# A second attention's value product turned round: values stationary in 32 columns, softmax sums from ScalarE's accumulator

### What does this kernel compute?

```python
q = (x @ Wq + bq).reshape(b, s, H, HD)
k = (x @ Wk + bk).reshape(b, s, H, HD)
v = (x @ Wv + bv).reshape(b, s, H, HD)
scores = einsum('bqhd,bkhd->bhqk', q, k) / sqrt(HD)
attn = softmax(scores, axis=-1)
o = einsum('bhqk,bkhd->bqhd', attn, v).reshape(b, s, d) @ Wo + bo
h = layernorm(x + o, ln1_g, ln1_b)
```

### What does the change do?

The value product is turned round. The values become the stationary operand: for each pair of heads a 32-column block, one head's 16 columns filled and the other's zero, so that four blocks stand side by side in TensorE's columns and two rounds add up in PSUM. The turned exponentials move, 108 columns each. The result then already has features on partitions, and the turn of the result and its copy on ScalarE go away. The sums come from the accumulator output of the eight exponentials. VectorE inverts them, GpSimd spreads the inverses over 16 columns per head, TensorE turns that to features by tokens, VectorE copies it to SBUF and multiplies the product with it. The bias of the values is folded into that of the output projection once, ahead of the loop.

```diff
-    v17 = pair("v17", [G, HEADS, HD + 1])
+    vz = pair("vz", [G, HEADS // 2, 4, HD])
 ...
-               ("q", 3, "q_copied")],
-        "MM": [("x2", 2, "x2_copied"), ("highway2", 1, "gate2_done"), ("pv", 5, "on_done"), ("y", 2, "h3_done"),
-               ("o", 5, "oT_copied_")],
+        "MM": [("x2", 2, "x2_copied"), ("highway2", 1, "gate2_done"), ("y", 2, "h3_done")],
-        "T": [("probs", 4, "pT_copied_")],
+        "T": [("pv", 5, "oT_made"), ("probs", 4, "pT_copied_")],
 ...
+        def spread(t):                                       # GpSimd
+            done(pool, "inv_done", t)
+            reused(pool, "rsT_done", t)
+            nc.gpsimd.tensor_tensor(rs[t.par][:, :, :], over(inv[t.par][:, :], 2, HD, [G, HEADS, HD]),
+                                    over(V("ones", 0, HD, rows_=G), 1, HEADS, [G, HEADS, HD]), ALU.mult).then_inc(s["rs_done"], 1)
 ...
         def attend(t):                                       # TensorE
             done(pe, "pT_copied_", t)
             done(pe, "v_copied", t)
+            done(pe, "rs_done", t)
             bank_read(pe, "pv", t)
-            for h in range(HEADS):
-                b, at = h // HALF, h % HALF * FOUR
-                mm = nc.tensor.matmul(T[0:G, b, at:at + FOUR], pT[t.par][:, h, :],
-                                      v17[t.par][:, b * HALF:(b + 1) * HALF, :].rearrange("p h d -> p (h d)"),
-                                      start=True, stop=True)
+            nc.tensor.transpose(T[:, 1, 0:G], rs[t.par][:, :, :].rearrange("p h d -> p (h d)"), Wident[0:G, 0:G])\
+              .then_inc(s["rsT_done"], 1)
+            for r in range(2):
+                for q in range(HALF):
+                    mm = nc.tensor.matmul(T[q * PAIR:(q + 1) * PAIR, 0, 0:G],
+                                          vz[t.par][:, q, 2 * r:2 * r + 2, :].rearrange("p k d -> p (k d)"),
+                                          pT[t.par][:, 2 * q + r, :], start=(r == 0), stop=(r == 1))
             mm.then_inc(s["pv_done_"], 1)
 ...
-            (project("v", x4T, "Wv", "x4T_copied", "v_done"), 4), (turn_o, 5), (turn_probs, 4)],
+            (project("v", x4T, "Wv", "x4T_copied", "v_done"), 4), (turn_probs, 4)],
 ...
         def exponentials(t):                                 # ScalarE
             done(act, "less_done", t)
             reused(act, "pT_done_", t)
+            reused(act, "inv_done", t)
             for h in range(HEADS):
                 e = nc.scalar.activation(ex[t.par][:, h, :], S[0:G, h // HALF, (h % HALF) * G:(h % HALF + 1) * G],
-                                         ACT.Exp, bias=less[t.par][:, h:h + 1])
+                                         ACT.Exp, bias=less[t.par][:, h:h + 1], accum_out=esum[t.par][:, h:h + 1])
             e.then_inc(s["ex_done"], 1)
 ...
-            (values, 4), (copy(oT, AT["o"][:, 0:G], "oT_done_", "wo_done", "oT_copied_", bias=col("bv1")), 5),
+            (values, 4),
 ...
         def reciprocals(t):                                  # VectorE
-            done(dve, "pv_done_", t)
-            nc.vector.reciprocal(rs[t.par][:, :].rearrange("p (b h) -> p b h", b=2), o[:, :, :, HD])\
-              .then_inc(s["rs_done"], 1)
+            done(dve, "ex_done", t)
+            reused(dve, "rs_done", t)
+            nc.vector.reciprocal(inv[t.par][:, :], esum[t.par][:, :]).then_inc(s["inv_done"], 1)
+
+        def keep_rs(t):
+            done(dve, "rsT_done", t)
+            nc.vector.tensor_copy(rsT[:, :], T[:, 1, 0:G]).then_inc(s["rsT_copied"], 1)
 
         def divide(t):
-            done(dve, "rs_done", t)
-            reused(dve, "oT_done_", t)
-            nc.vector.tensor_tensor(on[t.par][:, :, :].rearrange("p (b h) d -> p b h d", b=2), o[:, :, :, 0:HD],
-                                    over(rs[t.par][:, :].rearrange("p (b h) -> p b h", b=2), 3, HD, [G, 2, HALF, HD]),
-                                    ALU.mult).then_inc(s["on_done"], 1)
+            done(dve, "pv_done_", t)
+            done(dve, "rsT_copied", t)
+            reused(dve, "wo_done", t)
+            nc.vector.tensor_tensor(oT[t.par][:, :], T[:, 0, 0:G], rsT[:, :], ALU.mult).then_inc(s["oT_made"], 1)
 ...
-            (gate_sums, 3), (gate_reciprocals, 3), ...
+            (reciprocals, 6), (gate_sums, 3), (gate_reciprocals, 3), ...
-            (first_part, 3), (mix, 3), (reciprocals, 6), (divide, 6), ...
+            (first_part, 3), (mix, 3), (keep_rs, 6), (divide, 6), ...
```

More of the change, by code:

```diff
@@ L716, in block1 @@
     ROWS = HALF * HD
-    FOUR = HALF * (HD + 1)
+    PAIR = 2 * HD
     member = sb("member", [P, G], BF16)
@@ L749, in block1 @@
     xb = pair("xb", [G, P])
-    v17 = pair("v17", [G, HEADS, HD + 1])
+    vz = pair("vz", [G, HEADS // 2, 4, HD])
+    bvb = sb("bvb", [P, G])
+    bo2 = sb("bo2", [G, P])
     less = pair("less_", [G, HEADS])
@@ L753, in block1 @@
     pT = pair("pT_", [G, HEADS, G])
-    rs = pair("rs_", [G, HEADS])
-    on = pair("on_", [G, HEADS, HD])
+    rs = pair("rs_", [G, HEADS, HD])
+    esum = pair("esum_", [G, HEADS])
+    inv = pair("inv_", [G, HEADS])
+    rsT = sb("rsT_", [P, G])
     oT = pair("oT_", [P, G])
@@ L765, in block1 @@
              "rstd4_done mv5_done ve5_done rstd5_done x4_done xb_done x4T_done x4T_copied q_done_ q_copied k_done k_copied "
-             "kb_done v_done v_copied s_done less_done ex_done pT_done_ pT_copied_ pv_done_ rs_done on_done "
-             "oT_done_ oT_copied_ wo_done y5_done nb_done nT_done tT_copied logits_done logits_kept "
+             "kb_done v_done v_copied s_done less_done ex_done pT_done_ pT_copied_ pv_done_ inv_done rs_done rsT_done rsT_copied bv_spread bo_moved bo_made "
+             "oT_made wo_done y5_done nb_done nT_done tT_copied logits_done logits_kept "
              "routed1 less_found1 expo_done1 hot_ready1 ranks_done1 slots_done1").split()
@@ L847, in _ @@
         nc.gpsimd.memset(eps[:, :], EPS).then_inc(s["consts"], 1)
-        nc.gpsimd.memset(v17[0][:, :, :], 1.0).then_inc(s["consts"], 1)
-        nc.gpsimd.memset(v17[1][:, :, :], 1.0).then_inc(s["consts"], 1)
+        nc.gpsimd.memset(vz[0][:, :, :, :], 0.0).then_inc(s["consts"], 1)
+        nc.gpsimd.memset(vz[1][:, :, :, :], 0.0).then_inc(s["consts"], 1)
         pool.wait_ge(s["consts"], 5)
@@ L882, in add_bo @@
             after(pool, xb_kept[t.par], 16 * t.half)
-            nc.gpsimd.tensor_tensor(xb[t.par][:, :], x4[t.par][:, :], row("bo", G), ALU.add).then_inc(s["xb_done"], 1)
+            if isinstance(t.n, int) and t.n == 0:
+                pool.wait_ge(s["bo_made"], 1)
+            nc.gpsimd.tensor_tensor(xb[t.par][:, :], x4[t.par][:, :], bo2[:, :], ALU.add).then_inc(s["xb_done"], 1)
+        def spread(t):
[3 more added lines that the diff above has]
+                                    over(V("ones", 0, HD, rows_=G), 1, HEADS, [G, HEADS, HD]), ALU.mult).then_inc(s["rs_done"], 1)
         def send_row(g):
@@ L916, in _ @@
             (keys, 5), (differ(2, relu2, x1T, mix2, "x2_done"), 3), (root(0, mv0, ve0, rstd0, "x0_done"), 1),
-            (root(5, mv5, ve5, rstd5, "nb_done"), 8), (send_first(0), 8), (root(4, mv4, ve4, rstd4, "x4_done"), 4),
+            (root(5, mv5, ve5, rstd5, "nb_done"), 8), (send_first(0), 8), (root(4, mv4, ve4, rstd4, "x4_done"), 4), (spread, 6),
             (differ(1, relu1, x0T, mix1, "x1_done"), 2), (add_bo, 5), (send_first(1), 8), (send_second, 8)],
@@ L931, in _ @@
         pe.wait_ge(s["consts"], 7)
+        pe.wait_ge(s["bv_spread"], 1)
+        nc.tensor.matmul(S[0:G, 0, 0:P], bvb[:, :], V("Wo"), start=True, stop=True).then_inc(s["bo_moved"], 1)
         def highway(k, xin, x_name):
@@ L980, in turn_gp @@
             nc.tensor.transpose(AT["gp"][0:G, 0:G], gp[t.par][:, :], Wident[0:G, 0:G]).then_inc(s["gpT_done"], 1)
[L982 to L986, removed]
         def logits(t):
@@ L1055, in _ @@
             (highway(0, x0T, "x0T_copied"), 1), (turn("x2", x2T, "x2_done", "x2t_done", P), 2),
-            (project("out", oT, "Wo", "oT_copied_", "wo_done"), 6), (turn_gp, 2), (scores, 4),
+            (project("out", oT, "Wo", "oT_made", "wo_done"), 6), (turn_gp, 2), (scores, 4),
             (turn("x4", x4, "x4_done", "x4T_done"), 3), (gather, 2), (project_turned("k", "Wk", "k_done"), 3),
@@ L1145, in values @@
             reused(act, "pv_done_", t)
-            nc.scalar.activation(v17[t.par][:, :, 0:HD], AT["v"][0:G, 0:P].rearrange("p (h d) -> p h d", h=HEADS),
-                                 ACT.Identity).then_inc(s["v_copied"], 1)
+            nc.scalar.activation(vz[t.par][:, :, 0:4:3, :],
+                                 AT["v"][0:G, 0:P].rearrange("p (q r d) -> p q r d", q=HALF, r=2), ACT.Identity).then_inc(s["v_copied"], 1)
         pipeline(act, [
@@ L1178, in _ @@
         nc.vector.tensor_scalar(bq_scaled[:, :], col("bq1"), SCALE, None, ALU.mult).then_inc(s["halves"], 1)
+        nc.vector.tensor_copy(bvb[:, :], col("bv1").broadcast_to([P, G])).then_inc(s["bv_spread"], 1)
         dve.wait_ge(s["consts"], 7)
```

(23 more changed lines are left out.)

### What does the profiler show before the change?

The page is one execution under the profiler, slowest core; times in us unless marked ns, Lnnn a source line. Parts: engine busy times, 40 slices in busy tenths (PEclk is TensorE's granted clock), DMA queues, the critical chain, the costliest instruction groups (busy, mean ns, idle before and its releaser), DMA issues. The chain is left out here.

```text
span 479.4 us, 12116 instructions
## 1 busy us (share of the span) xinstructions
PE 397.1 (83%) x3006; PEld 318.0 (66%) x3007; DVE 283.9 (59%) x1037; ACT 307.7 (64%) x1018; POOL 195.3 (41%) x378
## 2 busy tenths in 40 slices
PE   4869899999865178899999999999899882399992
PEld 4646666676634156678878778878677772399992
DVE  2345655766655335577887787887577545145551
ACT  1456567777752034688888889889588742167771
POOL 1414434333321222345445446445556546034443
PEclk9989899999975555899999999999899965599997
DMA  5566656655440497335435434500111112133331
GB/s 188 171 194 165 222 168 169 194 175 177 116 139 18 134 408 273 111 114 184 151 121 184 152 113 157 185 15 17 30 39 37 42 41 73 42 79 89 98 85 40
DMA packets 46732, 61.22 MB, mean 128 GB/s; under 512 B 23144, under 2 KB 39356, under 8 KB 45664
## 3 DMA queue, kind: packets, MB, share of 16 engines
q1 hardware_dynamic: 41392, 47.98, 32.0%
q10 hardware_dynamic: 2592, 7.08, 4.7%
q0 software_dynamic: 2704, 5.65, 4.0%
HBM read 43.70 MB, written 34.54 MB: 163 GB/s over the span
## 5 line engine op out<-in xcount | busy, mean ns | idle before, releaser
L518 ACT ACTIVATE ex<-s,less 128x64 f32<-128x64 f32 x144 | 36.3, 336 | 16.6 <-DVE less L682 15.5
L1082 ACT ACTIVATE ex<-bank,less 108x108 f32<-108x108 f32 x176 | 44.5, 361 | 0.9 <-DVE less L1381 0.9
L859 POOL TENSOR_TENSOR rstd<-ve,pow_col 108x1 f32<-108x1 f32 x66 | 39.5, 598 | 5.2
L1470 POOL DMA_INDIRECT out<-res,to x25 | 24.0, 962 | 42.6 <-DVE res L1593 41.7
L412 PE MATMUL bank<-w,patch 128*128 128x128 f32 x216 | 32.1, 305 | 9.1 <-DMA patch<-patches 6.8
L1007 PE MATMUL bank<-v,pT 108*108 108x68 f32 x352 | 38.8, 265 | 0.4 <-ACT pT L1107 0.4
L1553 ACT ACTIVATE hT<-bank,first_w 128x128 f32<-128x128 f32 x100 | 28.6, 369 | 14.6 <-PE bank L1520 14.6
L1007 PEld LDWEIGHTS bank<-v,pT 108*108 108x108 f32 x352 | 36.7, 181 | 1.2 <-ACT pT L1107 0.7
L412 PEld LDWEIGHTS bank<-w,patch 128*128 128x128 f32 x216 | 28.8, 213 | 9.9 <-DMA w<-weights 5.4
L676 DVE TENSOR_TENSOR s<-bank,bs 128x512 f32<-128x512 f32 x18 | 12.4, 691 | 38.7 <-DMA bs<-bd_dram 38.7
L856 POOL TENSOR_TENSOR ve<-mv,eps_ 108x1 f32<-108x1 f32 x66 | 13.1, 198 | 53.5 <-DVE mv L1262 53.4
(11 more groups left out here) (215 smaller groups left out, 1183.1 us busy)
## 6 DMA issues: line engine op xcount, KB each, us to landing
sorted_dram<-empty SPq DMA_DIRECT2D x16, 1217.4 KB, 6.0
bd_dram<-bd SPq DMA_DIRECT2D x18, 508.0 KB, 2.9
patch<-patches ACTq DMA_DIRECT2D x18, 384.0 KB, 3.3
bs<-bd_dram SPq DMA_DIRECT2D x36, 128.0 KB, 3.2
W_sb<-W SPq DMA_DIRECT2D x1, 2064.0 KB, 12.5
W_sb<-W SPq DMA_DIRECT2D x1, 2048.0 KB, 13.7
rest<-sorted_dram SPq DMA_DIRECT2D x25, 65.0 KB, 1.9
nt<-sorted_dram SPq DMA_DIRECT2D x25, 64.0 KB
```

Source lines behind the costliest of these rows:

```text
L518: e = nc.scalar.activation(ex[t.par][:, h * IMAGES:(h + 1) * IMAGES], s1[t.par][:, h, :], ACT.Exp, bias=less[t.par][:, h:h + 1])
L859: nc.gpsimd.tensor_tensor(rstd[t.par][:, :], ve[t.par][:, :], pow_col[0:G, :], ALU.pow)\
L1082: e = nc.scalar.activation(ex[t.par][:, h, :], S[0:G, h // HALF, (h % HALF) * G:(h % HALF + 1) * G], ACT.Exp, bias=less[t.par][:, h:h + 1])
L1470: pool.indirect_dma_start(out=out, out_offset=bass.IndirectOffsetOnAxis(ap=to[t.par][:, 0:1], axis=0), in_=res[t.par][:, :], in_offset=Non ...
```

### What were the times without the change?

| | |
|---|---|
| time, median of 3 | 481.41 us (476.63 to 482.63) |
| the profiled execution | 481.16 us, span 479.4 us |
| TensorE busy (matmul), whole span | 397.1 us, 83% |
| ScalarE | 307.7 us, 64% |
| VectorE | 283.9 us, 59% |
| GpSimd | 195.3 us, 41% |

### Faster or slower?

New time over old: 1.062, so slower.

The kernel after takes 513.12 us (median of 4, 508.09 to 516.48), the kernel before 482.02 us beside it: a ratio of 1.062 (95% interval 1.056 to 1.068), slower. The profiled execution took 508.09 us, with a span of 506.3 us.

A forecast was written before the change was run, and what follows sets the result against it. TensorE bounds the step now (8.81 of 8.95 us); after the change a second loop does: 8.5 + 0.64 us of reads = 9.14 us, over some 20 steps about 4 us more, so 484 us (469 to 498).

The forecast's parts named there:

- the loop: Middle block: exponentials, turn, two highway layers, x2T, aT, next exponentials form a second loop of 8.5 us at least.
- The loop's slack: In the middle block's loop through exponentials and highway layers: about 0.4 us of slack in a step of 8.95 us.
- The size of a read: At the eight exponentials: 0.08 us per accumulator read, as for VectorE's only one, so 8 x 0.08 = 0.64 us.
- TensorE's relief: On TensorE: the value product's 1.71 us becomes perhaps 0.5 us if four passes run at once, else little less.
- The inverses' new way: Inverses and their spread on GpSimd (4.49 us busy) have a whole half step of room; VectorE's extra copy too.
- The strongest way to a faster time: Reads hide, the loop has more slack: step 8.4 us, time 470 us; faster by over 2% given 0.18.

### Why was the prediction wrong?

The prediction gave 484 us (469 to 498; its own sum, 0.19 us over some 20 steps on top of 481.41 us, comes to 485) and 513.12 us was measured, against 482.02 us before. The main cause of the outcome has two parts. The eight accumulator reads lengthen the exponentials, and with them a closed loop through ScalarE and TensorE, by 0.73 us in the shortest steps; added alone to the kernel before, they make it 495.35 us. And the shorter value product leaves TensorE with pauses in which its granted clock falls to half; with idle work put into those pauses, and nothing else changed, the kernel after takes 493.04 instead of 513.12 us.

**What bounds the block: the loop was right, its length was not.** The prediction found a loop (exponentials, turn, first and second highway layer, x2T, aT, next exponentials) that would set the step after the change, and put it at 8.5 us at least before, shorter than TensorE's 8.81 us of work. It is as long as the step already: with the reads left out of the kernel after, TensorE is busy for 7.84 us in a step instead of 8.81, and the shortest steps at full clock still take 8.85 and 8.88 us, as before.

**The loop's slack: the first step that failed.** It was estimated at 0.4 us, so that 0.64 us of reads would cost only some 0.2 us a step. In the shortest steps there is none. Between the end of the exponentials and the next aT every hand-over of the kernel after has the distance of before within 0.05 us (turn to highway layer 0.73 against 0.72 us, layer to relu 0.73 and 0.74, x1T to the second layer 0.67 and 0.68), and the step grew by 9.59 - 8.85 = 0.74 us, all that the exponentials grew. The prediction gave no row for its 0.4 us. The trace of the kernel before has such a gap ahead of the second highway layer, where x1T is ready (295.11 + 0.27 us) and TensorE loads the layer's weights only 0.40 us later:

```profile
295.11 0.27 DVE L1292 SCALAR_TENSOR_TENSOR x1T<-mixb,x0T 128x108 f32<-128x108 f32 x1
...
295.47 0.30 PEld L1050 LDWEIGHTS bank<-x4T,w 128*128 128x128 f32 x2 [0.30 <-ACT x4T L1101]
...
295.78 0.30 PEld L938 LDWEIGHTS bank<-x1T,w 128*128 128x128 f32 x2
```

But there TensorE is on its own way through the loop: turn, scores, turn of x4, wait for ScalarE's copy of it, k, second layer. Two branches meet at that place, and the slack of the one is not the slack of the loop.

**The size of a read: a little low.** 8 x 0.08 us was taken from VectorE's single read. On ScalarE the exponentials stand 0.32 instead of 0.25 us apart, 0.07 us each, and the last read adds its end: 2.75 - 2.02 = 0.73 us. With 20 steps that is 14.6 us, and the reads alone measured 495.35 - 480.9 = 14.5 us. So close a match is partly luck. In the profiles of that kernel and of the kernel before, the sixteen full steps beside the routing batch's average 9.62 against 9.01 us, 0.61 us more, as some steps before took up to 9.25 us; and 4.3 of the 14.1 us between the twenty steps of either lie in the first three, where the pipeline fills and the clock came back later.

**TensorE's relief: the step that cost most.** The prediction saw the product shrink to perhaps 0.5 us (it measured 0.58) and put the effect at nothing in its forecast, since the product lies off the loop; what TensorE's clock does when the engine pauses is no term of its sum. With the shorter product TensorE waits instead: 0.43, 0.54 and 0.66 us in one step of the kernel after. Within the stretch that holds these pauses, 2.70 of 3.91 us busy, the clock went from full to half; it stayed there for some 7 us, and since TensorE is in the loop, that step took 12.18 instead of 9.59 us. Six of twenty steps went so in the profiled execution, and their times beyond 9.59 us sum to 13.8 us; other steps with the same pauses kept the full clock, and what decides between them stays open. By the medians the pauses cost 513.12 - 493.04, some 20 us; by the two ratios, 1.062 and 1.029, some 16 us. The reads have a part in the pauses too: without them the three were 0.44, 0.23 and 0.24 us in a step at full clock. But the product is to blame as much as the reads: with the reads alone one pause of 0.5 us remained and the clock stayed full; with the turned product and no reads the kernel took 483.9 to 496.6 us at a mean clock of 0.842 to 0.871 over the span, against 0.882 to 0.906 in the kernel before; the same with idle work in the pauses took 478.95 us at 0.883 to 0.915. The Trainium skill (TensorE: Matmul & The Clock Gate, "A second HAM failure mode: psum-queue depth-cycling") tells of a kernel whose TensorE idled briefly and often between groups of matmuls, so that the clock swung between its two levels; this trace agrees, with 1.00 and 0.50 in stretches of one step.

**The inverses' new way: right.** The prediction held that the inverses' spread on GpSimd and VectorE's extra copy have room enough to cost nothing. Without the reads and with the clock held by idle work, the kernel with all of them took 478.95 us against 482.18 us before (ratio 0.994, 0.990 to 0.999).

**The strongest way to a faster time, reads that hide behind the exponentials' overlap: it did not come.** A read starts 0.23 us after its exponential, and the next exponential 0.09 us after the read, 0.32 us from the one before instead of 0.25.

### What carries over to other kernels?

When TensorE is busy for 98% of a step, ask still whether a loop through other engines has the same length; if so, taking away work of TensorE that lies off the loop brings pauses and no time, and the pauses can lower the clock, as they did here. A loop's slack is the smallest over all branches that meet in it, among them an engine's own list; a wait at one meeting point is not slack. Where the loop has no slack, an extra instruction on an engine in it is paid in full, eight times a step here, even though ScalarE was idle for a tenth of the step.

### What did the runs show of the hardware?

Sixteen passes of 108 columns, four blocks of 32 columns side by side, took 0.58 us, where eight turning passes of 108 columns take 0.95 us. That fits blocks that run at once; the weight loads are shorter too (32 instead of 108 columns, the sixteen in 0.34 us instead of 1.59), and no run separates the two. The Trainium skill (TensorEngine Tiling (Array Packing), "Theoretical Speedup") gives up to four times for 32 columns; the product went from 1.71 to 0.58 us, 2.9 times, with more columns per pass than before.

ScalarE's accumulator read is an instruction of its own, 0.19 us long after the first exponential of a step and 0.24 us after the last, but it moves the next exponential by only 0.07 us.

A kernel can become faster by work that nobody needs: 42 more passes a step brought 513.12 to 493.04 us, and in the full steps of the middle block the clock stayed at its upper level but for the one at the routing batch.
